# The first turn's four gathers ahead of the turns, the other twelve inside the first turn

## The chip, the core and the metric

The kernel runs on one core of a Trainium2 chip. The time is the device time of one execution in microseconds (us); the median of several executions counts. A profiled execution gives the trace. Engines: TensorE (PE in the rows; PEld its weight loads), VectorE (DVE), ScalarE (ACT), GpSimd (POOL), and SyncE (SP), which only issues transfers and waits. DMA queues carry transfers for SP, ACT and POOL.

## What is computed

Eight sequences of 256 tokens with 128 features go through eight layers; after each comes a residual sum and a layer norm:

```python
x = _layernorm(x + _L0_attn_ref(x, ...))    # linear attention
x = _layernorm(x + _L0_ffn_ref(x, ...))     # 8 routed experts, top 1
x = _layernorm(x + _L1_attn_ref(x, ...))    # latent attention with rope
x = _layernorm(x + _L1_ffn_ref(x, ...))     # two local-attention blocks
x = _layernorm(x + _L2_attn_ref(x, ...))    # Taylor linear attention
x = _layernorm(x + _L2_ffn_ref(x, ...))     # gated network, scaled weights
x = _layernorm(x + _L3_attn_ref(x, ...))    # cumulative cosine attention
x = _layernorm(x + _L3_ffn_ref(x, ...))     # 8 routed experts, top 2, and a shared one
```

## The kernel before

The kernel is written engine by engine: each engine has its own program, and semaphores join them. It has three stages.

The first stage does the first attention for all sequences and routes their 2048 tokens to experts. POOL scatters the tokens by indirect DMA into a table in HBM, sorted by expert. Then 23 blocks of 128 rows run through the experts (`blocks`): SP loads each block's weights into `resident` and stores its result back to the table (`store_y`).

The second stage is the turns. Four turns (`c` from 0 to 3) take two sequences each (`s`, the stream, 0 or 1) through the six layers between the two routed ones. Each engine's `sequence(c, s)` is a generator that yields due times; `woven` runs the two streams' generators in order of these due times while the program is written, so the numbers behind `yield` set only the order of the engine's instructions. Turn `c` begins on VectorE with `l1_sum` (line 1733), which adds the gathered expert results, in the tile `ball`, to the tokens in `xall`; it waits until the four gathers of its turn have landed (`s_gathered[c]` at 64). `spreads` then makes mean and variance, POOL turns the variance into `rstd` (`rsqrt`, line 2248), and VectorE applies both (`normed`, line 1727). PE transposes the result (line 700). POOL's `l2_prepare` (lines 2253 to 2256) fills two helper tiles. On VectorE the rope of the next attention follows (`l2_kq`: lines 1738 to 1754, with a pair of casts at line 1751), then PE spreads the parts with `stack`, ScalarE keeps them (`keep_stacks`, signal `st_in`), and the scores follow (`l2_scores`).

The third stage routes to experts once more and gathers again.

What stands around the change: on POOL, `gather(w, c)` (line 2239 in it) issues indirect DMAs of 128 rows each, four for turn `c` after the first routing (`w` = 0) and eight after the second; for `c` = 0 it first waits until the last blocks' results are in the table. All sixteen gathers of the first routing stand ahead of the turns. On SP the weights of layers 3 and 5 (`l3_in` and `l5_in`, lines 575 and 576) go into `resident` right behind the last `store_y`; the first readers are `l3_project` (semaphore `s_wb`) and `l5_gates` (`s_wa`).

Of the kernel before, what the change touches and what calls it, by code (L numbers as in the profile page):

```python
# [30 lines left out]
TURNS = NSEQ // STREAMS  # L31
# [204 lines left out]
def build(nc, x_in, first_in, xpos_in, small_in, l1_in, l3_in, l5_in, l7_in, const_in, constr_in, out):  # L236
    with ExitStack() as ctx:
# [3 lines left out]
        def sem(name):  # L241
            return ctx.enter_context(nc.semaphore(name))
# [3 lines left out]
        def signal(name, per_turn=1):  # L246
            at = next((t for t, names in SHARED.items() if name in names), name)
            if at not in tracks:
                tracks[at] = Track(sem, at)
            return Signal(tracks[at], per_turn)  # L250
# [13 lines left out]
        def W(name, a=0, b=None, rows=128):  # L264
            at, n = (FIRST if name in FIRST else SMALL)[name]
            return small[0:rows, at + a:at + (n if b is None else b)]
# [20 lines left out]
        def X(c, s):  # L287
            at = 2 * (STREAMS * c + s)
            return xall[:, at:at + 2, :]
# [18 lines left out]
        def view(s, at, *dims):  # L308
            n = int(np.prod(dims))
            ap = scr[s][:, at:at + n]  # L310
            if len(dims) == 2:
                return ap.rearrange("p (a b) -> p a b", a=dims[0])
            if len(dims) == 3:
                return ap.rearrange("p (a b c) -> p a b c", a=dims[0], b=dims[1])
            return ap
# [114 lines left out]
        s_scattered, s_gathered = sem("s_scattered"), [sem(f"s_gathered{c}") for c in range(TURNS)]  # L430
# [8 lines left out]
        st_full, st_in = signal("st_full", 4), signal("st_in", 4)  # L439
# [30 lines left out]
        def settle(eng):  # L470

            eng.sem_inc(settled[eng], 1)
# [30 lines left out]
        def of_block(n):  # L503

            first = n < BLOCKS1
            return (0, n, BLOCKS1) if first else (1, n - BLOCKS1, BLOCKS7)
# [23 lines left out]
        @block.sync  # L530
        def _(sp):
            sp.dma_start(small[:, 0:N_FIRST], first_in).then_inc(s_first, 16)
            for g in range(NSEQ):
                sp.dma_start(xall[:, 2 * g:2 * g + 2, :], x_in[g, :, :].rearrange("(t p) d -> p t d", p=128)).then_inc(x_in_done[g // 4], 16)
                if g == 3:
                    sp.dma_start(const[:, :], const_in).then_inc(s_const, 16)
            sp.dma_start(region_b[:, 0:N_CONSTR], constr_in).then_inc(s_stage, 16)
            sp.dma_start(view(1, 5120, 1024), xpos_in).then_inc(s_table, 16)
            sp.dma_start(small[:, N_SHARED:], small_in[:, N_SHARED:]).then_inc(s_small, 16)
            sp.wait_ge(s_zero, 1)  # L540
            for k in range(4):
                sp.dma_start(by_row.rearrange("(p k r) d -> p k (r d)", p=128, k=4)[:, k, :], zeros).then_inc(s_clear, 16)
            for q in V4:
                sp.wait_ge(dve_first[q], 2 * N_DVE_FIRST)
            sp.dma_start(small[:, 0:N_SHARED], small_in[:, 0:N_SHARED]).then_inc(s_small, 16)
            sp.wait_ge(s_constr, 1)
            sp.wait_ge(s_clear, 64)
            row_of = {}

            def load_w(n):  # L550
                w, b, _ = of_block(n)
                table, width = ((l1_in, N_ROW1), (l7_in, N_ROW7))[w]
                if b == 0:
                    sp.wait_ge(s_block_rows, w + 1)
                row_of[n] = sp.value_load(block_row[0:1, b:b + 1], min_val=0, max_val=E0 * PER_EXPERT + BLOCKS7 - 1)
                if b >= WB:
                    sp.wait_ge(b_down, n - WB + 1)
                    sp.wait_ge(b_y, n - WB + 1)
                sp.dma_start(blk_w[n % WB][:, 0:width],
                             table[bass.ds(row_of[n] // PER_EXPERT, 1), :, :].rearrange("o p r -> p (o r)")).then_inc(b_in[n % XB], 16)  # L560

            def store_y(n):
                sp.wait_ge(b_y, n + 1)
                sp.dma_start(rows[bass.ds(row_of[n], 1), :, :].rearrange("o p d -> p (o d)"), blk_y[n % YB]).then_inc(b_y_out[n % YB], 16)

            def blocks(first, many):
                for n in range(first, first + WB):
                    load_w(n)
                for n in range(first, first + many):
                    store_y(n)  # L570
                    if n + WB < first + many:
                        load_w(n + WB)

            blocks(0, BLOCKS1)
            sp.dma_start(region_b, l3_in).then_inc(s_wb, 16)
            sp.dma_start(region_a, l5_in).then_inc(s_wa, 16)
            sp.wait_ge(l7_routed[0], l7_routed.at(TURNS - 1))
            sp.wait_ge(l7_routed[1], l7_routed.at(TURNS - 1))
            blocks(BLOCKS1, BLOCKS7)
            for g in range(NSEQ):  # L580
                sp.wait_ge(s_last, g + 1)
                sp.dma_start(out[g, :, :].rearrange("(t p) d -> p t d", p=128), xall[:, 2 * g:2 * g + 2, :]).then_inc(out_done, 16)
            sp.wait_ge(out_done, 16 * NSEQ)
# [3 lines left out]
        def _(pe):  # L587
# [4 lines left out]
            def mm(out_, lhsT, rhs, start=True, stop=True):  # L592
                return pe.matmul(out_, lhsT, rhs, start=start, stop=stop)  # L593
# [97 lines left out]
            def sequence(c, s):  # L691
# [29 lines left out]
                def stack(s, full):  # L721

                    for w, (hi, lo, names) in enumerate(((0, 1, ("sel_kh", "sel_kl")), (2, 3, ("sel_qh", "sel_ql")))):
                        for b in range(2):
                            bank = P[s][2 * w + b]
                            for j in (2 * b, 2 * b + 1):
                                o = bank[:, 256 * (j % 2):256 * (j % 2) + 256]
                                mm(o, CR(names[0], j), parts[s][:, hi, :], True, False)
                                ins = mm(o, CR(names[1], j), parts[s][:, lo, :], False, True)
                            ins.then_inc(full[s], 1)  # L730

                def l2_scores(s, i, j):

                    if j == 0:
                        pe.wait_ge(l2_qm[s], l2_qm.at(c, i))
                        if i:
                            pe.wait_ge(l2_mu[s], l2_mu.at(c, i - 1))
                    else:
                        pe.wait_ge(l2_su[s], l2_su.at(c, 4 * i + j - 1))
                    for t in range(2):  # L740
                        ins = mm(P[s][0][:, 256 * t:256 * t + 256], qmask[s][i][:, j, 128 * t:128 * t + 128], kst[s][:, j, :])
                    ins.then_inc(l2_s[s], 1)
# [314 lines left out]
                pe.wait_ge(l2_split[s], l2_split.at(c))  # L1057
                pe.wait_ge(l2_vs[s], l2_vs.at(c))
                stack(s, st_full)
                yield 25  # L1060
                pe.wait_ge(st_in[s], st_in.at(c, 3))
                for j in range(4):
                    yield 25 + 1.7 * j
                    l2_scores(s, 0, j)
# [1131 lines left out]
        def _(pool):  # L2196
# [34 lines left out]
            def gather(w, c):  # L2231
                if c == 0:
                    last = (BLOCKS1, BLOCKS1 + BLOCKS7)[w]
                    for n in range(YB):
                        pool.wait_ge(b_y_out[n], 16 * ((last - n + YB - 1) // YB))
                for k in range(1 + w):
                    dst = got[k] if w else ball
                    for t in range(4 * c, 4 * c + 4):
                        g.indirect_dma_start(dst[:, t, :], None, by_row,  # L2239
                                             bass.IndirectOffsetOnAxis(ap=slots[:, k, t:t + 1], axis=0)).then_inc(s_gathered[c], 16)  # L2240

            for c in range(TURNS):
                gather(0, c)
            def sequence(c, s):

                def rsqrt(s, n):
# [3 lines left out]
                def l2_prepare(s):  # L2250

                    pool.wait_ge(x_ready[s], x_ready.at(c, 0))
                    g.tensor_tensor(at_xb[s], X(c, s), W("l2_ob").unsqueeze(1).to_broadcast([128, 2, 128]), ALU.add)
                    link(g.memset(at_v[s], 0.0))
                    settle(pool)
                    g.memset(at_v[s][:, :, :, DH1:DH1 + 1], 1.0).then_inc(l2_xb[s], 1)
# [40 lines left out]
                if c == 0:  # L2297
                    pool.wait_ge(s_small, 32)
                l2_prepare(s)
                if c:  # L2300
                    for n in range(4):
                        yield 40 + 10 * n
                        scatter(STREAMS * (c - 1) + s, 1, (n,))
# [151 lines left out]
```

## Time and profile before

| | us |
|---|---|
| median of 3 runs | 2033.57 |
| lowest and highest | 2032.06 and 2035.42 |
| the profiled execution | 2039.78 |
| its span, first to last instruction | 2037.8 |
| PE busy | 1515.4 (74%) |
| VectorE busy | 1008.0 (49%) |
| ScalarE busy | 859.4 (42%) |
| POOL busy | 400.1 (20%) |

Times in the rows below are counted from the start of the span. In the timeline a row may merge several instructions (x with their count); the brackets tell how long the engine was idle before, and what ended that.

### The profile page before, as it was taken

The numbers are of one execution on the slowest core, as the hardware profiler recorded it, in microseconds if no ns is written. First come the engines' busy times: TensorE is split into PE (matmuls) and PEld (weight loads), VectorE is DVE, ScalarE is ACT, GpSimd is POOL, SyncE is SP. The second block draws the span as 40 slices with busy tenths as digits, with TensorE's granted clock in tenths as the row PEclk, the third lists the DMA queues.
The fourth block names the chain that finished last, engine by engine and source line by source line (L and its number), as shares of the span: only waits on it lengthen the run. The fifth ranks groups of instructions, "written<-read, shape, count | busy, mean of one in ns | idle before, by whom it ended". The sixth has DMA issues, their size and how long they took to land.

```text
span 2037.8 us, 28441 instructions
## 1 busy us (share of the span) xinstructions
PE 1515.4 (74%) x9958; PEld 1211.0 (59%) x9958; DVE 1008.0 (49%) x3000; ACT 859.4 (42%) x2466; POOL 400.1 (20%) x388
## 2 busy tenths in 40 slices
PE   5493968779777686887969678788686868878570
PEld 5392746657566474766757557575564747656560
DVE  4533665731546556523455766325466565144224
ACT  1131555643515455454325655525163564552220
POOL 2303051310010414100020432100205041000115
PEclk7696979889988898989969898899788988899795
DMA  8363000000000000000000000000000000000671
GB/s 351 120 235 142 1 1 1 1 1 1 0 3 9 1 1 1 1 1 0 1 11 1 1 1 1 1 1 1 11 1 1 1 1 1 1 1 1 203 218 56
DMA packets 36077, 70.50 MB, mean 35 GB/s; under 512 B 4960, under 2 KB 25056, under 8 KB 34912
## 3 DMA queue, kind: packets, MB, share of 16 engines
q1 hardware_dynamic: 23936, 58.32, 8.1%
q0 software_dynamic: 3072, 6.30, 0.9%
q10 hardware_dynamic: 8928, 4.07, 0.7%
q8 instruction: 80, 1.31, 0.3%
q14 instruction: 61, 0.50, 0.1%
HBM read 49.40 MB, written 19.27 MB: 34 GB/s over the span
## 4 chain that ended last, share of the span: by engine, by line
PE 55%; DVE 22%; ACT 9%; issue 6%; POOL 5%; DMA 2%; SPq 2%; ACTq 0%; DVEq 0%; POOLq 0%
PE P L593 50%; DVE scr L489 3%; PE P L845 2%; POOL scr L2239 1%; ACT opr L1291 1%; ACT scr L1392 1%; DVE tiny L1776 1%; DVE scr L1841 1%; PE P L827 1%; POOL rstd L2248 1%; DVE scr L1826 1%; DVE stats L1715 1%; DVE xall L1727 1%; PE P L700 1%; DVE tiny L1807 1%
## 5 line engine op out<-in xcount | busy, mean ns | idle before, releaser
L593 PE MATMUL P<-scr 128*128 128x64 f32 (+4 forms) x2112 | 262.9, 340 | 11.8 <-ACT scr L1392 8.2
L593 PE MATMUL P<-opr 128*128 128x256 f32 (+1 forms) x896 | 202.2, 323 | 54.1 <-ACT opr L1298 26.7
L593 PE MATMUL P<-scr,resident 128*128 128x256 f32 (+2 forms) x1200 | 236.8, 354 | 3.8 <-ACT scr L1234 3.8
L2248 POOL TENSOR_TENSOR rstd<-ve,const 128x2 f32<-128x2 f32 x64 | 45.6, 714 | 966.5 <-DVE ve L1721 956.4
L593 PEld LDWEIGHTS P<-scr,resident 128*128 128x128 f32 (+1 forms) x1200 | 203.2, 200 | 28.7 <-ACT scr L1234 4.4
L593 PEld LDWEIGHTS P<-scr 128*128 128x128 f32 (+2 forms) x2112 | 182.3, 152 | 62.0 <-issue 11.9
L593 PEld LDWEIGHTS P<-opr 128*128 128x128 f32 x896 | 153.9, 212 | 99.4 <-issue 77.4
L1858 DVE CUSTOM_DVE_ANT_0 scr<-P,const,tiny 128x128 f32<-128x128 f32 (+1 forms) x256 | 94.2, 414 | 96.1 <-PE P L593 95.6
L1354 ACT ACTIVATE scr<-scr,tiny 128x128 f32<-128x128 f32 (+1 forms) x256 | 113.8, 445 | 62.8 <-DVE tiny L1858 62.3
L593 PE MATMUL P<-resident,shT 128*128 128x512 f32 x192 | 109.5, 722 | 32.5 <-DVE scr L1826 19.4
L593 PE MATMUL P<-opr,constr 128*128 128x256 f32 x512 | 109.9, 311 | 29.8 <-DVE scr L1767 29.2
L2262 POOL TENSOR_TENSOR tiny<-tiny,const 128x8 f32<-128x8 f32 (+1 forms) x48 | 109.6, 2294 | 94.9 <-DVE tiny L1813 94.9
L593 PE MATMUL P<-scr,qTm 128*128 128x128 f32 (+1 forms) x512 | 117.1, 379 | 13.3 <-ACT scr L1346 12.5
L1776 DVE TENSOR_REDUCE tiny<-P 128x2 f32<-128x512 f32 x128 | 87.8, 692 | 61.1 <-PE P L593 59.2
L593 PE MATMUL P<-resident,scr 128*128 128x128 f32 (+1 forms) x916 | 117.1, 277 | 0.8 <-DVE scr L1667 0.5
L593 PEld LDWEIGHTS P<-resident,scr 128*128 128x128 f32 (+1 forms) x916 | 110.7, 193 | 2.2 <-DVE scr L1667 0.7
L593 PEld LDWEIGHTS P<-opr,constr 128*128 128x128 f32 x512 | 90.9, 219 | 31.3 <-issue 31.1
L2002 DVE TENSOR_TENSOR scr<-P,const 128x384 f32<-128x384 f32 x128 | 70.7, 557 | 75.0 <-PE P L593 74.9
L827 PE MATMUL P<-const,scr 128*128 128x128 f32 x256 | 46.9, 314 | 78.5 <-DVE scr L1848 78.5
L593 PEld LDWEIGHTS P<-scr,qTm 128*128 128x128 f32 x512 | 85.6, 224 | 28.6 <-ACT scr L1346 23.7
L700 PE MATMUL P<-const,xall 128*128 128x128 f32 x128 | 29.4, 314 | 93.0 <-DVE xall L1727 88.6
L593 PEld LDWEIGHTS P<-resident,shT 128*128 128x128 f32 x192 | 40.0, 220 | 93.9 <-issue 37.1
(233 smaller groups left out, 2802.4 us busy)
## 6 DMA issues: line engine op xcount, KB each, us to landing
resident<-in_l SPq DMA_DIRECT2D x39, 384.0 KB, 4.3
resident<-in_l SPq DMA_DIRECT2D x23, 578.0 KB, 6.6
rows<-resident SPq DMA_DIRECT2D x4, 2688.0 KB, 28.8
scr<-rows ACTq DMA_DIRECT2D x62, 64.0 KB, 4.2
rows<-scr SPq DMA_DIRECT2D x62, 64.0 KB, 4.1
resident<-in_l SPq DMA_DIRECT2D x1, 3114.0 KB, 10.9
resident<-in_l SPq DMA_DIRECT2D x1, 2816.0 KB, 18.1
small<-in_small SPq DMA_DIRECT2D x1, 2588.0 KB, 14.2
```

Of the source, the lines that this page charges most:

```text
L489: ins = engine.tensor_tensor(b[:, :, k, :], q[:, :, 1 - k, :], sin, ALU.mult)
L593: return pe.matmul(out_, lhsT, rhs, start=start, stop=stop)
L700: ins = pe.transpose(P[s][0][:, 128 * t:128 * t + 128], src[:, t, :], ident)
L827: ins = pe.transpose(P[s][3][:, 256 * k + 128 * t:256 * k + 128 * t + 128], l3_tok[s][:, k, t, 128 * p:128 * p + 128], ident)
L845: ins = pe.transpose(P[s][h % 2][:, 128 * b:128 * b + 128], l3_sm[s][:, h % 2, 128 * b:128 * b + 128], ident)
L1291: nc.scalar.mul(qmask[s][i], f32(qst[s]), C(name, i, i + 1)).then_inc(done[s], 1)
L1354: ins = nc.scalar.activation(b, b, ACT.Exp, scale=-1.0, bias=tiny[s][:, a + t:a + t + 1], accum_out=tiny[s][:, 128 + 8 * t + h:129 + 8 * t ...
L1776: v.tensor_reduce(m_tok[s][:, :, j], P[s][0][:, :].rearrange("p (t k) -> p t k", t=2), X_AXIS, ALU.max).then_inc(l2_su[s], 1)
L1858: ins = v.tensor_tensor_reduce(l3_sm[s][:, h % 2, lo:hi], P[s][h % 2][:, lo:hi], C("band", lo, hi), inverses(s, t, 0)[:, h:h + 1], 3.0e38, ...
L2002: v.tensor_tensor(l6_at[s][:, h % 4, :], P[s][h % 2][:, 0:384], C("tri"), ALU.mult).then_inc(l6_atd[s], 1)
L2248: g.tensor_tensor(rstd[s][:, :], ve[s][:, :], C("mhalf", 0, 2), ALU.pow).then_inc(rstd_ready[s], 1)
L2262: g.tensor_tensor(tiny[s][:, 32 + a:32 + b], tiny[s][:, a:b], C("mhalf", 0, b - a), ALU.pow).then_inc(l3_rn[s], 1)
```

## The change

Four things are changed. POOL issues only the first turn's four gathers ahead of the turns. The other twelve follow inside the first turn, in the first stream's sequence at due time 20, which lies behind both streams' `l2_prepare`. SP waits until the first four gathers have landed before it loads the weights of layers 3 and 5. On PE the wait for the kept stacks moves into `l2_scores`, ahead of its first scores.

```diff
             blocks(0, BLOCKS1)
+            sp.wait_ge(s_gathered[0], 64)
             sp.dma_start(region_b, l3_in).then_inc(s_wb, 16)
             sp.dma_start(region_a, l5_in).then_inc(s_wa, 16)
...
                     if j == 0:
+                        if i == 0:
+                            pe.wait_ge(st_in[s], st_in.at(c, 3))
                         pe.wait_ge(l2_qm[s], l2_qm.at(c, i))
...
                 stack(s, st_full)
-                yield 25
-                pe.wait_ge(st_in[s], st_in.at(c, 3))
                 for j in range(4):
...
-            for c in range(TURNS):
-                gather(0, c)
+            gather(0, 0)
...
                 l2_prepare(s)
+                yield 20
+                if c == 0 and s == 0:
+                    for n in range(1, TURNS):
+                        gather(0, n)
                 if c:
```

POOL's order at the start of the turns, before. The rows with `ball` are the gathers, those with `rstd` are `rsqrt`, and those from 2253 to 2256 are `l2_prepare` of the two streams:

```order
L2239 DMA ball<-rows,slots 128x128 [waits b_y_out2,b_y_out3,b_y_out1,b_y_out0]
L2239 DMA ball<-rows,slots 128x128 x15
L2248 TENSOR_TENSOR rstd<-ve,const 128x2 [waits var_ready_0]
L2248 TENSOR_TENSOR rstd<-ve,const 128x2 [waits var_ready_1]
L2253 TENSOR_TENSOR scr<-xall,small 128x256 [waits x_ready_0,s_small]
L2254 MEMSET scr 128x1024
L2256 MEMSET scr 128x32 [waits pool_link]
L2253 TENSOR_TENSOR scr<-xall,small 128x256 [waits x_ready_1,s_small]
L2254 MEMSET scr 128x1024
L2256 MEMSET scr 128x32 [waits pool_link]
L2248 TENSOR_TENSOR rstd<-ve,const 128x2 [waits var_ready_0]
```

The same place in the changed kernel, where the gather's line is 2240:

```order
L2240 DMA ball<-rows,slots 128x128 [waits b_y_out2,b_y_out3,b_y_out1,b_y_out0]
L2240 DMA ball<-rows,slots 128x128 x3
L2248 TENSOR_TENSOR rstd<-ve,const 128x2 [waits var_ready_0]
L2248 TENSOR_TENSOR rstd<-ve,const 128x2 [waits var_ready_1]
L2253 TENSOR_TENSOR scr<-xall,small 128x256 [waits x_ready_0,s_small]
L2254 MEMSET scr 128x1024
L2256 MEMSET scr 128x32 [waits pool_link]
L2253 TENSOR_TENSOR scr<-xall,small 128x256 [waits x_ready_1,s_small]
L2254 MEMSET scr 128x1024
L2256 MEMSET scr 128x32 [waits pool_link]
L2240 DMA ball<-rows,slots 128x128 x12
L2248 TENSOR_TENSOR rstd<-ve,const 128x2 [waits var_ready_0]
```

Twelve gathers have moved from ahead of the first `rstd` to behind the second stream's `l2_prepare`, ahead of the next `rstd`.

SP's order behind the last blocks, before. The two `resident` rows are the weights of layers 3 and 5, the row behind them begins the second routed layer:

```order
L564 ISA [waits b_y]
L564 DMA rows<-scr 128x128
L575 DMA resident<-in_l 128x6228
L576 DMA resident<-in_l 128x5632
L555 TENSOR_LOAD block_row [waits s_block_rows,l7_routed_1,l7_routed_0]
```

And in the changed kernel:

```order
L564 ISA [waits b_y]
L564 DMA rows<-scr 128x128
L576 DMA resident<-in_l 128x6228 [waits s_gathered0]
L577 DMA resident<-in_l 128x5632
L555 TENSOR_LOAD block_row [waits s_block_rows,l7_routed_1,l7_routed_0]
```

Nothing has moved on SP; the first load has a wait, and the second stands behind it.

## Rows read from the trace of the kernel before

**Rows 1.** The page: the chain that ended last, share of the span by engine.

```profile
PE 55%; DVE 22%; ACT 9%; issue 6%; POOL 5%; DMA 2%; SPq 2%; ACTq 0%; DVEq 0%; POOLq 0%
```

**Rows 2.** Timeline, all engines, into the first turn: start us, us, engine, line, operation.

```profile
152.76 0.43 SPq L575 DMA_DIRECT2D resident<-in_l  x1
...
154.82 1.02 POOL L2239 DMA_INDIRECT ball<-rows,slots  x1 [63.85 <-DMA rows<-scr]
...
158.78 0.94 POOL L2239 DMA_INDIRECT ball<-rows,slots  x1 [0.30 <-issue]
...
167.06 0.43 DVE L1733 TENSOR_TENSOR res<-ball,xall 128x256 f32<-128x256 f32 x1 [10.66 <-DMA ball<-rows,slots]
...
174.76 1.41 POOL L2248 TENSOR_TENSOR rstd<-ve,const 128x2 f32<-128x2 f32 x2
175.53 2.52 DVE L1727 TENSOR_SCALAR xall<-res,mv,rstd 128x128 f32<-128x128 f32 x4 [5.49 <-POOL rstd L2248]
...
176.28 0.66 PE L700 MATMUL P<-const,xall 128*128 128x128 f32 x2 [24.39 <-DVE xall L1727]
...
181.40 0.48 DVE L1738 SCALAR_TENSOR_TENSOR scr<-P,small,const 128x256 f32<-128x256 f32 x1 [3.35 <-PE P L593]
```

**Rows 3.** DMA issues: operation, count, KB each, median us from issue to landing.

```profile
resident<-in_l SPq DMA_DIRECT2D x1, 3114.0 KB, 10.9
resident<-in_l SPq DMA_DIRECT2D x1, 2816.0 KB, 18.1
...
scr<-rows,slots POOLq DMA_INDIRECT x32, 2.4
...
ball<-rows,slots POOLq DMA_INDIRECT x16, 7.5
```

**Rows 4.** Timeline of the gathers at the kernel's end, and their first reader.

```profile
1988.28 0.94 POOL L2239 DMA_INDIRECT scr<-rows,slots  x1 [0.30 <-issue]
...
1990.72 0.64 DVE L2176 SCALAR_TENSOR_TENSOR res<-scr,mix,ball 128x128 f32<-128x128 f32 x2 [13.73 <-DMA scr<-rows,slots]
```

**Rows 5.** Timeline of VectorE at the start of the second turn.

```profile
599.70 0.42 DVE L1733 TENSOR_TENSOR res<-ball,xall 128x256 f32<-128x256 f32 x1
...
602.59 0.60 DVE L1727 TENSOR_SCALAR xall<-res,mv,rstd 128x128 f32<-128x128 f32 x2
603.52 1.70 DVE L1727 TENSOR_SCALAR xall<-res,mv,rstd 128x128 f32<-128x128 f32 x2 [0.33 <-POOL rstd L2248]
608.49 0.48 DVE L1738 SCALAR_TENSOR_TENSOR scr<-P,small,const 128x256 f32<-128x256 f32 x1 [3.27 <-PE P L593]
```

**Rows 6.** Timeline of POOL from 240 to 1120 us.

```profile
255.76 0.71 POOL L2248 TENSOR_TENSOR rstd<-ve,const 128x2 f32<-128x2 f32 x1 [75.29 <-DVE ve L1721]
...
608.00 1.08 POOL L2219 DMA_INDIRECT rows<-xall,slots  x1 [0.77 <-issue]
...
616.98 0.95 POOL L2219 DMA_INDIRECT rows<-xall,slots  x1 [0.30 <-issue]
682.53 0.72 POOL L2248 TENSOR_TENSOR rstd<-ve,const 128x2 f32<-128x2 f32 x1 [64.59 <-DVE ve L1721]
...
1112.49 0.72 POOL L2248 TENSOR_TENSOR rstd<-ve,const 128x2 f32<-128x2 f32 x1 [67.83 <-DVE ve L1721]
```

**Rows 7.** Line 1751 by stretch: us, VectorE busy (x), PEclk, DMA share, GB/s.

```profile
187.00:189.00 2.00, 0.49 (x2) 1.00 0.00 0
...
1042.00:1045.00 3.00, 0.73 (x2) 1.00 0.13 44
```

**Rows 8.** PE by stretch: us, PE busy (x), PEclk, DMA share, GB/s.

```profile
104.00:152.00 48.00, 47.03 (x391) 0.94 0.69 240
...
176.00:194.00 18.00, 9.73 (x40) 0.78 0.00 1
...
1030.00:1050.00 20.00, 11.03 (x40) 0.67 0.08 27
```

**Rows 9.** Timeline of VectorE at the start of the third turn.

```profile
1026.67 0.42 DVE L1733 TENSOR_TENSOR res<-ball,xall 128x256 f32<-128x256 f32 x1
```

## The prediction

> **What bounds the kernel now.** I read the whole page first, then the stretch that the change touches, then other places of the same trace where the same operations run in other company. The chain that ended last is over half PE, but it changes hands all the time [rows 1], so a saving counts only where a wait really ends late. Between the first routed layer and the first turn such a place exists. The page's own list of waits for that stretch is replaced here by the timeline [rows 2]: PE does nothing for 24.39 us, until its first transpose at 176.28. The reader should follow who holds it up. POOL is released at 154.82 and issues sixteen gathers, one after the other, each about 0.94 us with 0.30 us between. VectorE needs only the first four (the fourth starts at 158.78) for `l1_sum` of both streams, but it waits 10.66 us, until 167.06, for them to land. Then, with the variances of both streams done, it waits another 5.49 us for POOL's `rstd`, which starts only at 174.76, because twelve more gathers stand ahead of it in POOL's order. So two waits lie end to end on the path: a slow landing, and a busy POOL. All engines go on from there.
>
> **Part one, the landing.** SP issues the 6 MB of weights for later layers from 152.76 on, just ahead of the gathers [rows 2]. These two loads take 10.9 and 18.1 us to land, so they are in flight while the gathers are: the sixteen gathers have a median of 7.5 us from issue to landing, the thirty-two at the end of the kernel, with no such load beside them, 2.4 us [rows 3]. At the end it is seen directly: the eighth gather there starts at 1988.28 and VectorE, which needs it, goes on at 1990.72, 2.44 us later [rows 4]. With the loads held back until the four have landed, I take the same 2.44 us: 158.78 + 2.44 = 161.22 in place of 167.06, a gain of 5.84 us. The other end is that the loads are not the reason: then 167.06 stays and the gain of this part is 0.
>
> **Part two, POOL.** After its fourth gather POOL is free at 159.72, before the first variance exists. What the stretch then takes can be read from the second turn, where POOL has nothing ahead of its `rstd` [rows 5]: from the first `l1_sum` (599.70) to the first normalisation (602.59) 2.89 us, to the first rope instruction (608.49) 8.79 us. So the first normalisation comes at 161.22 + 2.89 = 164.11 instead of 175.53 (11.42 us earlier), and the first rope instruction at 161.22 + 8.79 = 170.01 instead of 181.40 (11.39 us). I take 11.4 us; of that 5.84 is the landing and 5.58 is POOL (175.53 − 167.06 = 8.47 us shrinks to 2.89).
>
> **Part three, what the moved gathers cost.** Twelve gathers now follow `l2_prepare` of both streams. In the second turn the first transfer behind `l2_prepare` starts at 608.00, 8.30 us after `l1_sum` [rows 5, 6]: here at 169.5, and twelve of them at 1.25 us end at 184.5. The instruction behind them in POOL's order is the next `rstd`, which today comes at 255.76 after 75.29 us of idle POOL [rows 6]: 11 us earlier it still has 60 us to spare. Their data is wanted by the second turn's `l1_sum`, over 400 us later. So on POOL they are free; without that cover they would cost their 15.0 us. Beside them VectorE runs its rope and split. That company also exists already: in the second turn POOL issues eight scatters of the same kind from 608.00 to 617.93 [rows 6], beside the same rope. The pair of casts there, which is the most sensitive place I found, takes 0.49 us without a transfer and up to 0.73 us with one [rows 7]. Bounds: 0 to the twelvefold of 0.24 us, 2.9 us, if every transfer met such a cast. The stretch holds two such pairs, one for each stream, and most of its other work reads what PE wrote, so I take one meeting, 0.2 us of loss.
>
> **Part four, the wait on SP and the loads behind it.** Behind the new wait stand on SP only the two loads, and behind those a wait for the last turn. The loads leave about 8.8 us later, from 161.5 on, and land by 161.5 + 18.1 = 179.6. Their first reader is the first projection of layer 3, which follows the `rstd` at 255.76 [rows 6], or about 244 then. The cover is 64 us, the cost nothing; without cover it would be 8.8 us. What is new is that 6 MB move while the turn's first 18 us run. The nearest row for that is the block stage, where DMA was busy 69% of the time and PE worked 47.03 of 48 us [rows 8], so I take 0. The upper end is one stall as long as the gathers suffered in that company, 7.5 − 2.4 = 5.1 us [rows 3].
>
> **Part five, the wait moved on PE.** It stands ahead of the same matmul as before, in the same order of instructions: 0.
>
> **The clock at the turn's start.** The granted clock over the rope stretch is 0.78 of full speed in the first turn and 0.67 in the third [rows 8]; between the two levels, 1.2 and 2.4 GHz, it rises later after the start in the third. From `l1_sum` to the second `rstd` the second turn takes 682.53 − 599.70 = 82.83 us, the third 1112.49 − 1026.67 = 85.82 us [rows 5, 6, 9]. Laid on 161.22, the `rstd` of 255.76 comes at 244.05 or at 247.04, so 11.7 or 8.7 us earlier. The first turn today takes 255.76 − 175.53 = 80.23 us from its normalisation, the quick kind; I keep that, and 3.0 us is the price if not.
>
> **Sum.** −11.4 + 0.2 = −11.2 us on everything behind, since each later stage starts from the one ahead of it. The profiled execution took 2039.78 us (span 2037.8 and 2.0 around it), 6.2 us above the median of the three runs; its time would become 2028.6, its span 2026.6, and the median 2033.57 − 11.2 = **2022.4 us**. A measurement of this kernel can tell about 0.2% (4 us) from no change.
>
> **The rivals.**
> *The landing stays slow.* If the gathers are slow for a reason of their own, `l1_sum` stays at 167.06 and only part two remains: 5.58 − 0.2 = 5.4 us, 2028.2 us. For it: in the trace of before no gather ran just behind the block stage without the loads. Against it: 2.4 us for the thirty-two at the end, and those stand just behind a block stage too. 0.07.
> *The loads disturb the running turn.* Programs too come in by DMA, and a late piece would hold PE: 5.1 us lost, 6.1 gained, 2027.5 us. Against it: the block stage. 0.08.
> *The clock rises late.* 11.2 − 3.0 = 8.2 us, 2025.4 us. For it: the third turn. Against it: the first and the second. 0.10.
> *VectorE is locked out by the gathers.* The place is the rope, from 170 on. If VectorE could not run while POOL issues, it would lose twelve times up to 1.08 + 0.30 = 1.38 us (the longest transfer there and its gap [rows 6]), 16.6 us: 16.6 − 11.4 = 5.2 us slower, 2038.8 us. It decides from 0.95 us lost per gather on. For it: two normalisations took 1.70 us beside `l2_prepare`, and 0.60 us without [rows 5], so POOL's work can hold VectorE. Against it: the casts beside transfers, 0.73 at worst [rows 7]. 0.03.
>
> The Trainium skill speaks for this last rival (SBUF — State Buffer, SBUF: two separate sides): VectorE and GpSimd share one pair of ports under an exclusive lock, held for the whole instruction, and the loser blocks fully; descriptors written by GpSimd are named as such a case. By that rule the 16.6 us would be paid and the time would be 2038.8. The trace agrees with it for POOL's arithmetic (1.70 against 0.60 us) and hardly for its transfers (0.24 us).
>
> That the change does not do what it says is ruled out for POOL and SP by their orders, which show the twelve gathers and the wait where they are meant to be.
>
> **How the numbers follow.** The forecast, 2022.4, has 0.72; its own band is the runs' spread of 3.4 us around it. The range starts at 2018.0: the best reading of the first turn, 11.7 us, one later turn with the quick clock in place of the slow one, 3.0 us, and 0.9 us of spread. It ends at 2028.5, which takes in the late clock, the disturbed turn and the slow landing. Faster by over 0.2% means below 2029.5: the forecast and the first three rivals, 0.97, less 0.04 for two of these rivals together: 0.93. Slower by over 0.2% means above 2037.6: 0.03. The rest, two rivals together, is 0.04.
>
> **What would show it.** Right: `l1_sum` about 6.4 us after the first gather starts, PE's idle stretch near 13 us, the first normalisation about 2.9 us behind `l1_sum`, twelve gathers beside the rope with the casts under 0.8 us a pair, and the second `rstd` about 89 us behind the first gather's start. Wrong: a landing still near 12 us after the first gather, casts or rope instructions stretched towards 1 us, or a new idle stretch of PE in its first 20 us.

## The result: 4.7 us faster, less than half of the forecast

Over 20 runs each the changed kernel took 2029.46 us (2024.95 to 2031.65) and the kernel before 2034.12 us (2032.06 to 2038.42): a ratio of 0.9974 with an interval from 0.9968 to 0.9981. The forecast was 2022.4 us, in a range that ended at 2028.5. The sign was right, the size was not: 4.7 us of 11.2 arrived by the medians.

### The profile after

The profiled execution took 2030.91 us, with a span of 2028.9. First the timeline of all engines, in order of time, from the first gather to the first stack of the first turn; it answers to [rows 2].

```profile
155.56 1.01 POOL L2240 DMA_INDIRECT ball<-rows,slots  x1 [64.11 <-DMA rows<-scr]
...
159.51 0.94 POOL L2240 DMA_INDIRECT ball<-rows,slots  x1 [0.30 <-issue]
162.03 0.35 SPq L576 DMA_DIRECT2D resident<-in_l  x1
162.10 0.42 DVE L1734 TENSOR_TENSOR res<-ball,xall 128x256 f32<-128x256 f32 x1 [4.98 <-DMA ball<-rows,slots]
...
163.73 0.83 POOL L2248 TENSOR_TENSOR rstd<-ve,const 128x2 f32<-128x2 f32 x1 [3.28 <-DVE ve L1722]
...
165.00 0.59 DVE L1728 TENSOR_SCALAR xall<-res,mv,rstd 128x128 f32<-128x128 f32 x2
...
165.74 0.66 PE L701 MATMUL P<-const,xall 128*128 128x128 f32 x2 [13.12 <-DVE xall L1728]
...
170.25 1.01 POOL L2240 DMA_INDIRECT ball<-rows,slots  x1 [0.54 <-issue]
170.97 0.48 DVE L1739 SCALAR_TENSOR_TENSOR scr<-P,small,const 128x256 f32<-128x256 f32 x1 [3.35 <-PE P L594]
...
177.38 0.49 DVE L1752 CAST opr<-scr 128x256 fp32r<-128x256 f32 x2
...
182.36 0.49 DVE L1752 CAST opr<-scr 128x256 fp32r<-128x256 f32 x2
...
184.07 0.94 POOL L2240 DMA_INDIRECT ball<-rows,slots  x1 [0.30 <-issue]
...
184.19 6.09 PE L594 MATMUL P<-opr,constr 128*128 128x256 f32 x32 [7.17 <-DVE scr L1768]
```

Up to here the path runs as forecast. The fourth gather's data is used 2.59 us after its start (162.10 − 159.51; 2.44 were taken), the first normalisation follows the sum by 2.90 us (2.89), PE's idle stretch is 13.12 us instead of 24.39, and the pairs of casts take 0.49 us beside the gathers.

The same timeline for POOL alone shows the second `rstd`, which answers to the 255.76 of [rows 6].

```profile
249.21 0.73 POOL L2248 TENSOR_TENSOR rstd<-ve,const 128x2 f32<-128x2 f32 x1 [64.20 <-DVE ve L1722]
```

Forecast was 244.05. So 5.2 us are missing by then: 0.9 us at the start of the sum (the block stage ended 0.7 us later in this execution), and 4.3 us between the sum and this `rstd` (87.11 us instead of 82.83). Most of that lies in the score stage, from PE's first stack to the `rstd`: 249.21 − 184.19 = 65.02 us. In the kernel before the first turn's was 61.41 (194.35 to 255.76). Of the signs that the prediction named for being right, the last is the one that did not come: this `rstd` stands 93.65 us behind the first gather's start, not about 89. Both stretches, by PE's work in them; the columns are the stretch, its length, PE busy (x and the count of its instructions), PEclk (the granted clock as a share of 2.4 GHz), DMA share and GB/s. After, with ten microseconds inside it ahead:

```profile
194.00:204.00 10.00, 8.79 (x33) 0.50 0.00 0
184.00:249.00 65.00, 59.40 (x559) 0.83 0.01 3
```

And before:

```profile
204.00:214.00 10.00, 8.56 (x40) 0.66 0.00 0
194.35:255.76 61.41, 55.43 (x560) 0.91 0.01 1
```

The same matmuls are spread over 3.6 us more, at a granted clock of 0.83 instead of 0.91. In the ten microseconds of the first scores the clock stood at 1.2 GHz throughout (0.50); before, it was at 2.4 GHz in part of them (0.66). No transfer shows in those ten microseconds (DMA share 0.00): the last weights had landed by about 179.5 (issued at 162.43, 17.1 us to land), and the last gather was issued at 184.07.

### The profile page after: what moved, and what is told of

It is laid out like the page before. It is cut to its first block, busy times and chain, and to the rows that moved or that the text cites. A ratio compares the mean times of both kernels' runs of the same rounds, so it can differ in the third digit from the quotient of the medians.

```text
span 2028.9 us, 28441 instructions
## 1 busy us (share of the span) xinstructions
PE 1516.1 (75%) x9958; PEld 1210.7 (60%) x9958; DVE 1007.0 (50%) x3000; ACT 859.6 (42%) x2466; POOL 400.3 (20%) x388
## 4 chain that ended last, share of the span: by engine, by line
PE 55%; DVE 22%; ACT 9%; issue 6%; POOL 4%; DMA 2%; SPq 2%; ACTq 1%; DVEq 0%; POOLq 0%
PE P L594 49%; DVE scr L489 3%; PE P L848 2%; POOL scr L2240 2%; ACT opr L1292 1%; ACT scr L1393 1%; DVE tiny L1777 1%; DVE scr L1842 1%; PE P L830 1%; DMA resident<-in_l 1%; DVE scr L1827 1%; POOL rstd L2248 1%; DVE stats L1716 1%; DVE xall L1728 1%; PE P L701 1%
## 6 DMA issues: line engine op xcount, KB each, us to landing
resident<-in_l SPq DMA_DIRECT2D x1, 2816.0 KB, 17.1
```

## The experiments

Two theories. **A**: the two waits are gone as forecast, and what is missing was lost again because PE, starting at another moment, gets less of the high clock in the first turn's score stage. **B**: the moved transfers, the weights or the twelve gathers, disturb the turn that now runs beside them. The kernels below were measured in groups ("calls" in the expectations), and the kernel before was measured again in each: it took 2037.6 to 2040.9 us. So a kernel is compared with the one before of its own group, and best with others of that group. "Score stage" is the time from the first turn's first stack to its second `rstd` in the profile.

### A delay ahead of the first turn

In the changed kernel, extra work on VectorE: chained memsets (each waits for the one ahead) of a tile that is all zero by then. The list of widths sets the length.

```diff
                     dve.wait_ge(s_gathered[c], 64)
+                    if c == 0 and s == 0:
+                        for w in [1024, 128]:
+                            link(v.memset(qTm[0].rearrange("p a b n -> p (a b n)")[:, 0:w], 0.0))
                     link(v.tensor_tensor(res[s][:, :, :], kept(c, s), X(c, s), ALU.add))
```

> The changed kernel, with 1.2 us of extra work (two memsets) on VectorE ahead of the first turn's first sum; nothing else. In the changed kernel the first normalisation came 10.5 us earlier, and a 5 to 6 us part of that was lost by the median. Theory A (the lost part is PE's clock: the first turn's score stage meets the rise of the clock at another point): the time does not follow the delay; it is below the changed kernel's 2029.5, down to 2024 to 2026. Theory B (the moved weights or gathers disturb the turn): the delay adds, 2030.7.

> The same with 3.4 us of extra work ahead of the first sum. Theory A: no rule that 3.4 us are added; anything from 2026 to 2033, with a score stage of the first turn as long as its share of low clock says. Theory B: 2032.9.

> The same with 11.5 us of extra work, so that the first turn starts about when it started before the change, with the weights and the twelve gathers still moved. Theory A: the time of before, 2034, and a score stage of about 61.4 us from the first stack to the second rstd, as before. Theory B: 2029.5 + 11.5 = 2041, slower than before by the 6.5 us that the moved transfers would cost.

Measured, against before in this group: with 1.2 us of delay 2027.32 against 2040.86 us, 0.9934 (0.9921 to 0.9948). With [1024, 1024, 1024, 384], which came to 3.9 us, 0.9943 (0.9929 to 0.9956). With twelve of 1024, 0.9991 (0.9982 to 1.0); each of these took 0.91 us and 0.28 us of chaining, so the delay was 14.1 us, not 11.5.

The path alone would put the three 10.0 us and 7.3 us below before and 2.9 us above it. They are at about −13, −12 and −2 us. Theory B would have put the last one above before by at least 7 us (its 14.1 us less the 4.7 to 7.0 us of the change). It stands below. All three also lie 3 to 6 us below the path. By the profiles that is the later turns' doing: from the third turn's first sum to the kernel's end they took 2.1, 6.3 and 4.5 us less than the profile of the kernel before shows there. So the totals hold more than the first turn, and its own score stage is the better witness. The profile of the shortest delay, first PE's first stack, then POOL's second `rstd`, then PE's stretches:

```profile
184.53 5.83 PE L594 MATMUL P<-opr,constr 128*128 128x256 f32 x32 [7.18 <-DVE scr L1771]
```

```profile
245.73 0.73 POOL L2251 TENSOR_TENSOR rstd<-ve,const 128x2 f32<-128x2 f32 x1 [59.66 <-DVE ve L1722]
```

```profile
194.50:204.50 10.00, 9.26 (x45) 0.66 0.00 0
184.50:245.70 61.20, 55.46 (x560) 0.91 0.02 4
```

The score stage takes 61.20 us at 0.91, with the gathers still running beside its first stack. The turn starts later than in the changed kernel and reaches the `rstd` earlier, at 245.73 instead of 249.21. From its sum (163.02) to that `rstd` it took 82.71 us, which is the quick kind that the forecast had taken (82.83), with the moved weights and gathers beside it.

### The gathers split, the weights at once

```diff
             blocks(0, BLOCKS1)
-            sp.wait_ge(s_gathered[0], 64)
             sp.dma_start(region_b, l3_in).then_inc(s_wb, 16)
```

> The gathers split as in the change, but the weights go out at once, as before. By the path the landing stays at about 167 us and only the wait for POOL goes: 5.6 us earlier at the first normalisation. Theory A: anything between 2026 and 2034, by the clock of the first turn. Theory B with the weights as the cause: 2028.5, the whole 5.6 us, since they land before the turn runs; with the twelve gathers as the cause: about 2034.

Measured 2037.33 us, 0.9981 (0.9972 to 0.999), 3.5 us below before where the path says 5.6. In the timeline the sum starts at 167.98, 12.01 us after the first gather, as before; the first normalisation follows it by 2.89 us, instead of 8.47. So the slow landing goes with the weights that are issued just ahead, and POOL's part of the gain stands by itself. The score stage was 62.43 us at 0.88. Neither form of theory B fits: it gave 5.6 us with the weights as the cause and nothing with the gathers.

### The changed kernel again, and a third delay

> The changed kernel itself, beside the kernels of this call on the same chip. Theory A: its first turn shows the long score stage (65 us from the first stack to the second rstd) where it shows a time near 2029.5, and 61.2 us where it shows one near 2025; by the path alone it is 10 to 11 us below the kernel before of the same call. Theory B: always 4 to 6 us below.

Measured 2033.54 us against 2040.55, 0.9964 (0.995 to 0.9977). Score stage 65.11 us at 0.83: the long one again.

The delay with [1024, 1024, 320], 2.6 us:

> The changed kernel with about 2.6 us of extra work on VectorE ahead of the first turn's first sum. Theory A: not 2.6 us more than the changed kernel of the same call, but from 2 us less to 5 us more, with the score stage of the first turn at 61.2 us if it is less. Theory B: 2.6 us more.

Measured 2033.28 us, 0.9963 (0.9949 to 0.9977), the same time as without the delay; score stage 62.29 us. The delay was given back.

### Matmuls that nobody reads

To hold the clock up, in two places of the changed kernel; 100 and 42 of them in the first run (shown), and in the second the 42 alone, in every turn:

```diff
             blocks(0, BLOCKS1)
+            for _ in range(100):
+                mm(bank_r[:, 0:128], ident, ident)
             pe.wait_ge(s_zd, 1)
...
                 pe.wait_ge(l2_split[s], l2_split.at(c))
+                if s == 0 and c in (0,):
+                    for _ in range(42):
+                        mm(P[0][0][:, 0:128], ident, ident)
                 pe.wait_ge(l2_vs[s], l2_vs.at(c))
```

> The changed kernel with matmuls on PE that nobody reads: 100 between the block stage and the first turn, where PE is idle for 13 us, and 42 ahead of the first turn's first stack, where it waits for VectorE. Theory A: the granted clock stays at 2.4 GHz into the first turn, its score stage takes 61.2 us or less, and the time is 3 to 5 us below the changed kernel of the same call. Theory B: the clock is not what is lost, so the same time, or a little more where the matmuls overrun.

> The changed kernel with the 42 matmuls ahead of the first stack in each of the four turns, and none ahead of the first turn. Theory A: every turn's score stage takes 61.2 us or less, which by the profile of the changed kernel is 3.8 us in the first turn and 1.3 us in the fourth: 3 to 6 us below the changed kernel of the same call, and with a smaller spread. Theory B: the same time.

Measured 2037.99 us, 0.9989 (0.9978 to 1.0), and 2035.79 us, 0.9974 (0.9964 to 0.9984). Both were sized wrongly. PE's timeline of the first:

```profile
151.72 22.50 PE L594 MATMUL P<-const 128*128 128x128 f32 x200
174.06 0.60 PE L703 MATMUL P<-const,xall 128*128 128x128 f32 x4
174.96 2.86 PE L594 MATMUL P<-xT,small 128*128 128x256 f32 x12 [0.30 <-ACT xT L1275]
...
183.87 9.64 PE L594 MATMUL P<-const 128*128 128x128 f32 x84 [1.71 <-DVE opr L1760]
193.27 4.08 PE L594 MATMUL P<-opr,constr 128*128 128x256 f32 x32
```

Each stands twice in the trace and took 0.225 us, so the 13 us gap was overrun by about 9 us: the first normalisation started at 164.36, PE's first transpose at 174.06, where 0.74 us lie between them in the changed kernel. The totals decide nothing, but the stages do show what the clock is worth: at a granted clock of 1.00 the twelve projections took 2.86 us and the stack 4.08 us, against 4.51 and 6.09 at 0.61 and 0.62 in the changed kernel. And the first run's score stage was the shortest of all, as theory A expected:

```profile
193.27:252.78 59.51, 53.66 (x563) 0.94 0.01 1
```

The same moved transfers, but PE busy ahead of the stage: 59.51 us in place of 65.02. The second run's four score stages took 63.76, 60.32, 64.04 and 60.32 us, so theory A's 61.2 us or less came in two of four. Sized anew, 52 and 22 in the changed kernel, and 104 and 22 in the kernel before:

> The changed kernel with matmuls that nobody reads, sized anew after the 100 and 42 of the run before overran their gaps (each took 0.225 us): 52 between the block stage and the first turn, 22 ahead of the first turn's first stack. Theory A: first stack 20 to 22 us behind the first sum, score stage 61.2 us or less, and 3 to 6 us below what the changed kernel took against before (0.9964 to 0.9974). Theory B: 0.9964 to 0.9974 again.

> The kernel before with the same: 104 such matmuls in its 24 us gap, 22 ahead of the first stack. With the first turn's clock the same on both sides, theory A expects the two kernels to differ by the path, 10 to 12 us; theory B expects them to differ by 4.7 to 7 us, as without.

Measured in one group: 2027.54 us, 0.9947 (0.9931 to 0.9963), and 2038.65 us, 1.0008 (0.9995 to 1.0021). They differ by 11.1 us. PE's stretches of the score stage, first of the changed kernel so warmed:

```profile
184.97:248.60 63.63, 57.94 (x563) 0.87 0.01 2
```

And of the kernel before:

```profile
194.45:258.40 63.95, 58.05 (x560) 0.87 0.01 1
```

Two parts of the expectation failed: the first stack came 23.1 us behind the sum, and the score stage took 63.6 us, not 61.2 or less. So few extra matmuls did not hold the clock up through the stage. But the stage is now alike on both sides, in length and in clock, and with that the two kernels are 11.1 us apart; the runs of one (2026.30 to 2028.97) and of the other (2034.18 to 2046.12) do not meet. Theory B expected 4.7 to 7.0. That the figure is so close to the path's 11.2 is partly luck: in the two profiles the kernels are 9.5 us apart at the first stack, 9.9 at the second `rstd` and 13.7 at the second turn's first sum, and the third turn takes 3.3 us back.

### SP's wait alone

The kernel before, with one line more:

```diff
             blocks(0, BLOCKS1)
+            sp.wait_ge(s_gathered[0], 64)
             sp.dma_start(region_b, l3_in).then_inc(s_wb, 16)
```

> The kernel before with SP's wait alone, all sixteen gathers still ahead of the turns. By the path VectorE's sum starts about 5.8 us earlier, but the first rstd still comes behind the sixteenth gather, so the first normalisation stays where it was: no gain, 0 within 2 us; the weights land about 9 us later, unread. Theory A adds nothing, since the turn starts where it did. Theory B with the weights as the cause: up to 6 us slower than before.

Measured 2038.64 us, 1.0002 (0.9991 to 1.0013). Its timeline, all engines, shows the gain of the landing, and where it ends:

```profile
162.02 0.43 DVE L1734 TENSOR_TENSOR res<-ball,xall 128x256 f32<-128x256 f32 x1 [5.01 <-DMA ball<-rows,slots]
...
174.37 0.94 POOL L2240 DMA_INDIRECT ball<-rows,slots  x1 [0.30 <-issue]
175.34 1.41 POOL L2249 TENSOR_TENSOR rstd<-ve,const 128x2 f32<-128x2 f32 x2
176.11 2.52 DVE L1728 TENSOR_SCALAR xall<-res,mv,rstd 128x128 f32<-128x128 f32 x4 [11.11 <-POOL rstd L2249]
```

The sum starts early, and VectorE then waits 11.11 us for the `rstd` behind the sixteenth gather instead of 5.49. Alone this half of the change is worth nothing that shows; late weights cost nothing that shows either.

### The delays once more, beside the changed kernel

> The changed kernel with 1.2 us of delay once more, on another draw. Theory A, if the first turn's place against the clock is what decides: again 10 to 13 us below the kernel before of the same call, against 5 to 7 for the changed kernel. If the first result was luck of that call: 3.5 to 6 us below.

Measured 2027.7 us, 0.9947 (0.9932 to 0.9963); score stage 61.20 us. Then four kernels in one group, the widths [640] and [1024, 640] for 0.6 and 1.7 us:

> The changed kernel a third time, on the same chip as the delayed ones of this call. Theory A: first score stage (first stack to second rstd) of about 65 us in the profile again, at a granted clock of about 0.83, and 5 to 7 us below the kernel before. If the 65 us of two profiles were chance: 61 to 63 us here.

> The changed kernel with 0.6 us of delay ahead of the first turn's first sum. Theory A: between the changed kernel and the one with 1.2 us of delay, that is either the long score stage and 0.6 us more, or the short one and 3 to 5 us less. Theory B: 0.6 us more than the changed kernel of this call.

> 1.2 us of delay, now beside the changed kernel on one chip. Theory A: score stage of 61.2 us at a granted clock of about 0.91, and 3 to 6 us below the changed kernel of this call, although it starts 1.2 us later. Theory B: 1.2 us above it.

> 1.8 us of delay. Theory A: the short score stage again, up to 62.5 us, and 1 to 5 us below the changed kernel of this call. Theory B: 1.8 us above it.

Measured: the changed kernel 2030.77 us, 0.9966 (0.9956 to 0.9976); 0.6 us of delay 2029.42, 0.9957 (0.9945 to 0.997); 1.2 us 2028.94, 0.9956 (0.9943 to 0.9969); 1.7 us 2031.08, 0.9966 (0.9953 to 0.9978). By the medians no delay was paid as theory B has it: 0.6 and 1.2 us came out 1.4 and 1.8 us below the changed kernel, 1.7 us level with it. But theory A's gains (3 to 5, 3 to 6 and 1 to 5 us) did not come in full either, and the 1.2 us of delay showed 62.53 us at 0.87 here, not 61.2 at 0.91. Inside this group the intervals overlap, so a single pair proves little; the score stages speak more plainly:

| first turn starts later than in the changed kernel by | score stage in the profiles, us |
|---|---|
| 0 (the change; three profiles) | 65.02, 65.11, 65.15 |
| 0.6 us | 61.40 |
| 1.2 us (three profiles) | 61.20, 61.20, 62.53 |
| 1.7 us | 62.41 |
| 2.6 us | 62.29 |
| 3.9 us | 61.47 |
| 14.1 us | 61.37 |

The stretch of the third profile of the changed kernel reads as the first two:

```profile
183.70:248.90 65.20, 59.62 (x560) 0.83 0.01 3
193.70:203.70 10.00, 8.73 (x34) 0.50 0.00 0
```

The delayed kernels with short score stages carry the same moved transfers. In the source they differ only by the memsets ahead of the first turn's first sum.

A version that beats both? The 1.2 us delay stood at 0.9934, 0.9947 and 0.9956 of before in three groups, the change itself at 0.9974, 0.9964 and 0.9966 in three; the warmed changed kernel stood at 0.9947. All point the same way, but in the one group with both the intervals overlap, and a delay that works by the clock's moment is not a rule to build on.

## Why the prediction was wrong, step by step

**The landing** was right: 2.59 us instead of 2.44. That the weights ahead of them cause the old 12 us is shown from both sides: with the wait alone the sum starts 6.6 us after the first gather (162.02), with the split alone 12.0 us (167.98). The first four gathers took a median of 7.5 us from issue to landing before, 2.5 after, 2.6 with the wait alone and 7.3 with the split alone.

**POOL** was right: 2.90 us from sum to normalisation. Each half alone: 0 for the wait, which sits behind POOL, and 3.5 us for the split, where the path says 5.6.

**The wait moved on PE** was right at 0: PE's instructions stand in the same order in both traces, and PE is idle 1.84 us ahead of the first scores, 1.86 before.

**The moved gathers** cost nothing; the 0.2 us that were taken for the casts did not appear (0.49 us a pair; the 0.73 of [rows 7] is from the third turn, in the second the pairs took 0.52 and 0.49). They started at 170.25 (169.5) and ended at 185.01, 64 us ahead of the next `rstd`.

**The lock-out rival** is out: had VectorE waited 0.95 us for each gather, the rope would be 11 us longer; from its first instruction to the first stack it took 13.22 us beside the gathers (170.97 to 184.19), and 12.95 in the kernel before with POOL silent (181.40 to 194.35). The exclusive lock that the Trainium skill describes (SBUF — State Buffer, SBUF: two separate sides) binds VectorE's operations in a 2-port mode or with two SBUF inputs, the latter only against a GpSimd operation that reads SBUF; the prediction charged it to the whole rope. The trace agrees with the lock for POOL's arithmetic (a pair of normalisations beside `l2_prepare` took 1.71 us, 0.59 without) and shows nothing of it for the casts beside gathers (0.49 us a pair).

**The weights beside the running turn** cost nothing that shows: with 1.2 us of delay, and the weights in flight beside it, the turn took 21.5 us from its sum to the first stack, where the second turn of before, without them, took 21.6.

**The clock at the turn's start** is the step that failed: "I keep that, and 3.0 us is the price if not". The quick kind was not kept, and the price was larger. From sum to second `rstd` it was 87.11 us, where the second turn of before takes 82.83 and the third 85.82: 4.3 us lost instead of 3.0, 3.8 of it in the score stage (65.02 us against 61.23 in the second turn of before). That stage in the second and the third turn of before:

```profile
621.30:682.53 61.23, 55.47 (x560) 0.91 0.01 1
1050.02:1112.49 62.47, 56.79 (x560) 0.88 0.00 1
```

That a late rise of the clock was possible was read, but it was taken as a matter of the first matmuls of the turn, with a chance of 0.10, and its price was bounded by what other turns happened to show. The loss lay later, among the first scores, in a kind that no turn of before had.

The rest is arithmetic, not shown. By medians 6.5 us are missing in the 20 runs of the result. If they ran as the profile did, the first turn accounts for about 4 of them, and about 2 stay open. Turns also come in two kinds further on, with score stages of 61.2 and 62.5 us and stack stages to match, about 3 us apart in all; the profile of before had two of the slower kind and that of the change one. Which kinds the other runs had, no trace tells. In the later groups 11.2 − 7.0 = 4.2 and 11.2 − 7.4 = 3.8 us were missing, which the first turn covers. Why PE gets the low clock at exactly this start stays open: what was shown is that with the start moved by 0.6 us or more the clock came back in all eight profiles, to 0.87 to 0.91 in the score stage.

## What to carry to other kernels

A saved wait shows up whole at the place where it was, and can still be partly lost in the next stage in which PE works in short bursts between other engines: price such a stage with room for a lower granted clock than the old profile happens to show. To tell a clock effect from contention, look whether transfers move in the slow stretch at all (here the DMA share was 0.00), and delay the changed kernel by a microsecond or two: contention with transfers that move along keeps its cost and adds the delay, the clock may give it back. Read the stage and not only the total, as later stages vary by some us of their own. And when two waits lie end to end on one path, removing the first alone may give nothing, as SP's wait did here.

## What was not expected of the hardware

A kernel with 1.2 us more work on its path ran no slower, and by 1.8 us in the medians faster, than the one without. The clock stood at 1.2 GHz for ten microseconds of the score stage while PE was busy in 8.79 of them by the trace. Of the matmuls issued ahead of that stage, 22 did not keep it up (63.6 us at 0.87); 42, with 100 more ahead of the turn, did (59.51 us at 0.94).
